# Rows of 64 columns padded to 65 in the products, two norms' split halves and the recurrence's logarithm

**Profiler page.** One profiled execution on the slowest core, in us unless ns is written; L12 is line 12 of the kernel. 1 busy time (PEld: TensorE's weight loads), 2 busy tenths in 40 slices (PEclk: granted clock), 3 DMA queues, 4 the chain that ended last, 5 costly groups with the idle time before them and its releaser, 6 DMA issues.

```text
span 489.3 us, 5531 instructions
## 1 busy us (share of the span) xinstructions
PE 385.2 (79%) x1642; PEld 213.6 (44%) x1642; DVE 357.5 (73%) x680; ACT 316.2 (65%) x522; POOL 215.2 (44%) x214
## 2 busy tenths in 40 slices
PE   1560637596827899979998899899899999997891
PEld 1230314252414456446644554454564564454531
DVE  4499987979887897997969868882998772852200
ACT  2255575875664669876787769668737866837542
POOL 1145444505493248442942493456356162354201
PEclk9955557779576999988998999999999999999695
DMA  7300000000000000000000000000000000001101
GB/s 224 117 21 0 21 1 24 0 21 0 1 1 22 0 1 0 2 0 23 22 1 1 1 1 22 2 0 21 1 1 1 1 21 0 1 0 23 23 0 43
DMA packets 10349, 8.18 MB, mean 17 GB/s; under 512 B 832, under 2 KB 9808, under 8 KB 10192
## 3 DMA queue, kind: packets, MB, share of 16 engines
q1 hardware_dynamic: 10320, 7.83, 5.8%
HBM read 5.73 MB, written 2.10 MB: 16 GB/s over the span
## 4 chain that ended last, share of the span: by engine, by line
PE 44%; DVE 12%; ACT 6%; issue 5%; POOL 3%; POOLq 0%; DVEq 0%; ACTq 0%
PE p L1276 8%; PE p L1265 8%; PE p L1234 5%; PE p L1190 3%; PE p L1267 3%; DVE prod L970 3%; PE p L1196 2%; PE p L1118 2%; PE p L1215 2%; POOL prod L426 2%; ACT L484 2%; PE p L1137 2%; PE p L1242 2%; DVE xltok L826 1%; PE p L1207 1%
## 5 line engine op out<-in xcount | busy, mean ns | idle before, releaser
L484 ACT ACT_TABLE_LOAD x65 | 83.4, 1283 | 1.9 <-PEq L1475 0.7
L426 POOL TENSOR_TENSOR prod<-prod 128x512 f32<-128x512 f32 (+1 forms) x48 | 73.2, 1539 | 22.5 <-DVE prod L1009 20.9
L1265 PE MATMUL p<-h,w 128*128 128x512 f32 x192 | 65.7, 478 | 2.2 <-ACT unmask L667 0.9
L674 ACT ACTIVATE he<-p,vec 128x512 f32<-128x512 f32 x64 | 42.8, 685 | 37.1 <-PE p L1276 25.6
L1276 PE MATMUL p<-he,wt 128*128 128x512 f32 x128 | 63.4, 600 | 0.3 <-ACT he L674 0.3
L1009 DVE TENSOR_TENSOR prod<-p,kv 128x512 f32<-128x512 f32 x64 | 40.1, 682 | 7.1 <-PE p L1234 7.0
L970 DVE TENSOR_TENSOR prod<-p,kv 128x1024 f32<-128x1024 f32 x32 | 37.2, 1215 | 8.8 <-ACT kv L634 8.8
L1265 PEld LDWEIGHTS p<-h,w 128*128 128x128 f32 x192 | 38.1, 204 | 11.5 <-issue 5.4
L1118 PE MATMUL p<-cst,xltok 128*128 128x128 f32 x32 | 7.8, 390 | 42.3 <-DVE ztok L828 42.3
L1234 PE MATMUL p<-attn,spread 128*128 128x512 f32 x128 | 40.7, 452 | 0.0
L1196 PE MATMUL p<-kk,wt 128*128 128x512 f32 x64 | 32.4, 606 | 0.0
(11 more groups left out here) (198 smaller groups left out, 893.5 us busy)
## 6 DMA issues: line engine op xcount, KB each, us to landing
xtok<-x SPq DMA_DIRECT2D x16, 128.0 KB, 2.9
out<-otok SPq DMA_DIRECT2D x16, 128.0 KB, 2.5
prod<-setup_only SPq DMA_DIRECT2D x1, 1536.0 KB, 8.3
wt<-weights SPq DMA_DIRECT2D x1, 576.0 KB, 8.3
wt<-weights SPq DMA_DIRECT2D x1, 256.0 KB, 3.7
pen<-penalty_rows SPq DMA_DIRECT2D x1, 256.0 KB, 10.1
cst<-consts SPq DMA_DIRECT2D x1, 197.5 KB, 3.0
wt<-weights SPq DMA_DIRECT2D x1, 196.0 KB, 5.1
```

Source lines behind the costliest of these rows:

```text
L426: g.tensor_tensor(a, a, b, ALU.add).then_inc(s_add, 1)
L484: a.preload_act_table_set(functions)
L674: a.activation(he[:, e % 2, :], ps("pre", 8 * j + e)[:, :], ACT.Gelu, bias=V(f"be{e}")).then_inc(s_he, 1)
L1265: t.matmul(ps("pre", 8 * j + e)[:, :], w1[:, wp, e * C:e * C + C], h2[:, hp, :], start=(wp + hp == 0), stop=False)
```

**Timings so far.**

| what | value |
|---|---|
| median of 3 runs | 491.72 us |
| the profiled execution, timed by itself | 491.11 us |
| its span in the trace | 489.3 us |
| mean granted TensorE clock | 0.881 |
| TensorE busy | 385.2 us (79%) |
| VectorE busy | 357.5 us (73%) |
| ScalarE busy | 316.2 us (65%) |
| GpSimd busy | 215.2 us (44%) |
| the chain that ended last, by engine | TensorE 44%, VectorE 12%, ScalarE 6%, issue 5%, GpSimd 3% |
| of it the adds of the products (L426) | 2% |
| the adds of the products on GpSimd | 48 of them, 73.2 us |
| single-pass matmuls that read xg2 or h2 (L1190, L1265, L1274) | 96, 192 and 16 of them |

**Computes.**

```python
# recurrence over time, log-sum-exp stabilised
ww = w + bb
p = jnp.maximum(ww, kk)
e1 = jnp.exp(ww - p)
e2 = jnp.exp(kk - p)
aa = e1 * aa + e2 * vv
bb = p + jnp.log(e1 + e2 + WKV_EPS)
...
# channel mix
xn = _layernorm(x, g2, b2)
kk = xn @ W_cm
...
# attention over the 8 sequences of a step, 16 heads of 8 channels
scores = jnp.einsum('tbhd,sbhd->bhts', q, k) * scale
attn = jax.nn.softmax(scores, axis=-1)
ctx = jnp.einsum('bhts,sbhd->tbhd', attn, v).reshape(T, B, C)
attn_out = ctx @ out_w.T + out_b
h = _layernorm(x + attn_out, ln1_g, ln1_b)
...
# experts
for e in range(E):
    he = jax.nn.gelu(flat @ w1[e].T + b1[e], approximate=False)
    oe = he @ w2[e].T + b2[e]
    out = jnp.where((assign == e)[:, None], oe, out)
return _layernorm(h + moe_out, ln2_g, ln2_b)
```

**Modification.** Each row of 64 columns gets one unused column behind it in the tiles prod (products), xg2 and h2 (split halves), and the tile bbx, whose rows had 64 columns and a carry, goes from 65 to 66 columns a row. All readers and writers address the same 64 (or 65) columns of a row as before. The lists of steps and the waits are unchanged. The setup data that is loaded over prod goes through the same flat view, 8 columns longer for each block of 512.

```diff
-        bbx = sb("bbx", [128, B, TC + 1])
+        bbx = sb("bbx", [128, B, TC + 2])
...
-        xg2 = sb("xg2", [128, 2, N], F32R)
+        xg2 = sb("xg2", [128, 2, B, TC + 1], F32R)
...
-        prod = sb("prod", [128, B, N])
-        boot = prod[:, :, :].rearrange("p s n -> p (s n)")
+        prod = sb("prod", [128, B, B, TC + 1])
+        boot = prod[:, :, :, :].rearrange("p s b t -> p (s b t)")
...
-        h2 = sb("h2", [128, 2, N], F32R)
+        h2 = sb("h2", [128, 2, B, TC + 1], F32R)
...
             def tm_bb(n):
-                g.tensor_tensor(bbx[:, :, :], bbx[:, :, :], mx[:, :, :], ALU.add).then_inc(s_bb, 1)
+                g.tensor_tensor(bbx[:, :, 0:TC + 1], bbx[:, :, 0:TC + 1], mx[:, :, :], ALU.add).then_inc(s_bb, 1)
...
             def cm_xlo(j):
-                g.tensor_tensor(xg2[:, 1, :], xg[:, :], xg2[:, 0, :], ALU.subtract).then_inc(s_xlo, 1)
+                g.tensor_tensor(xg2[:, 1, :, 0:TC], v3(xg[:, :]), xg2[:, 0, :, 0:TC], ALU.subtract).then_inc(s_xlo, 1)
...
-                    a, b = prod[:, 2 * step, :], prod[:, 2 * step + 1, :]
+                    a, b = prod[:, 2 * step, :, 0:TC], prod[:, 2 * step + 1, :, 0:TC]
-                    p4 = prod[:, :, :].rearrange("p (u w) n -> p u w n", w=4)
-                    a, b = p4[:, :, 0, :], p4[:, :, 2, :]
+                    p4 = prod[:, :, :, :].rearrange("p (u w) b t -> p u w b t", w=4)
+                    a, b = p4[:, :, 0, :, 0:TC], p4[:, :, 2, :, 0:TC]
-                    a, b = prod[:, 0, :], prod[:, 4, :]
+                    a, b = prod[:, 0, :, 0:TC], prod[:, 4, :, 0:TC]
...
             def at_hlo(j):
-                g.tensor_tensor(h2[:, 1, :], h[:, :], h2[:, 0, :], ALU.subtract).then_inc(s_hlo, 1)
+                g.tensor_tensor(h2[:, 1, :, 0:TC], v3(h[:, :]), h2[:, 0, :, 0:TC], ALU.subtract).then_inc(s_hlo, 1)
...
-                a.activation(bbx[:, :, :], dx[:, :, :], ACT.Ln).then_inc(s_lnd, 1)
+                a.activation(bbx[:, :, 0:TC + 1], dx[:, :, :], ACT.Ln).then_inc(s_lnd, 1)
...
-                a.activation(xg2[:, 0, :], xn[:, :], ACT.Identity, scale=V("g2"), bias=V("b2")).then_inc(s_xhi, 1)
+                a.activation(xg2[:, 0, :, 0:TC], v3(xn[:, :]), ACT.Identity, scale=V("g2"), bias=V("b2")).then_inc(s_xhi, 1)
...
             def at_hhi(j):
-                a.activation(h2[:, 0, :], y4[:, :], ACT.Identity, scale=V("g3"), bias=V("b3")).then_inc(s_hhi, 1)
+                a.activation(h2[:, 0, :, 0:TC], v3(y4[:, :]), ACT.Identity, scale=V("g3"), bias=V("b3")).then_inc(s_hhi, 1)
...
-                v.tensor_tensor(prod[:, 2 * i:2 * i + 2, :].rearrange("p s (b t) -> p s b t", b=B), q, k,
+                v.tensor_tensor(prod[:, 2 * i:2 * i + 2, :, 0:TC], q, k,
...
-                v.tensor_tensor(v3(prod[:, s, :]), v3(ps("ex", 8 * j + s)[:, :]), val, ALU.mult).then_inc(s_pv, 1)
+                v.tensor_tensor(prod[:, s, :, 0:TC], v3(ps("ex", 8 * j + s)[:, :]), val, ALU.mult).then_inc(s_pv, 1)
...
-                    ins = t.matmul(ps("hid", 4 * j + f)[:, :], wcm2[:, wp, f * C:f * C + C], xg2[:, xp, :], start=(wp + xp == 0),
+                    ins = t.matmul(v3(ps("hid", 4 * j + f)[:, :]), wcm2[:, wp, f * C:f * C + C], xg2[:, xp, :, 0:TC], start=(wp + xp == 0),
...
-                        ins = t.matmul(ps("sc", j)[32 * i:32 * i + 32, :],
+                        ins = t.matmul(v3(ps("sc", j)[32 * i:32 * i + 32, :]),
-                                       prod[:, 2 * i + odd, :], start=(odd == 0), stop=(odd == 1))
+                                       prod[:, 2 * i + odd, :, 0:TC], start=(odd == 0), stop=(odd == 1))
...
-                t.matmul(ps("out", j)[:, :], wt[:, W_OUT:W_OUT + C], prod[:, 0, :], start=True, stop=True).then_inc(s_ops, 1)
+                t.matmul(v3(ps("out", j)[:, :]), wt[:, W_OUT:W_OUT + C], prod[:, 0, :, 0:TC], start=True, stop=True).then_inc(s_ops, 1)
...
-                    t.matmul(ps("pre", 8 * j + e)[:, :], w1[:, wp, e * C:e * C + C], h2[:, hp, :], start=(wp + hp == 0),
+                    t.matmul(v3(ps("pre", 8 * j + e)[:, :]), w1[:, wp, e * C:e * C + C], h2[:, hp, :, 0:TC], start=(wp + hp == 0),
...
-                        t.matmul(ps("moe", j)[:, :], centre_r[:, :], h2[:, part, :], start=(part == 0), stop=False)
+                        t.matmul(v3(ps("moe", j)[:, :]), centre_r[:, :], h2[:, part, :, 0:TC], start=(part == 0), stop=False)
```

**Estimate beforehand.** TensorE was taken to bound the kernel, with 44% of the chain; 491.7 us less 0.5 from GpSimd, nothing from the other engines, gave about 491.2, pulled to 491.0 by the spread of repeats; 8 times in 10 between 487.8 and 493.6.

**After the run.** Change in run time: +0.47%.

The changed kernel takes 493.23 us (median of 13 runs, 491.53 to 495.35) against 490.61 us (13 runs, 489.06 to 492.24): ratio 1.0047, 95% interval 1.0029 to 1.0066. It is slower by half a per cent; the ratios and their intervals go by the means of the runs. The profiled execution has a span of 492.4 us against 489.3, and a mean granted clock of 0.875 against 0.881.

The account below looks back on a forecast made before the run.

Parts of the forecast that it names:

- TensorE's cost of reading padded rows: TensorE matmuls reading padded rows: nothing added, from 0.87 us on interrupted x2 rows against 0.86 us contiguous.
- The strongest way to slower: 304 single-pass matmuls with padded moving rows, 10% more on 0.23 us each: 7 us, 498 us; over 1% slower had chance 0.07.
- The predicted gain of 0.5 us from GpSimd: GpSimd's low halves and logarithm additions save 2.4 us, of which at most a fifth lies on the chain: 0.5 us.
- the adds of the products as unchanged: GpSimd's 48 adds of products: both inputs in rows of 65, 2080 bytes apart, as in bx; no change.
- a gain of 0.1 us on each low half: GpSimd's low halves of both norms become the mixed case of row lengths: 0.1 us gained each, 16 times.
- The sum: GpSimd's time: low halves 0.1 us 16 times, logarithm addition perhaps 0.1 us 8 times; 2.4 us gained.
- the gain of the addition: GpSimd's addition to the logarithm, rows of 66 against 65: perhaps 0.1 us gained, 8 times.
- The forecast that the time stays within 1%: Whole kernel: time within 1% of the kernel before, chance 0.81; faster by over 1% 0.12, slower 0.07.
- the reading that the padded products change nothing: Padded products: GpSimd's 48 adds unchanged, VectorE's writes at the speed of their PSUM input, so nothing added.

**Why the direction was wrong, and what cost the time.**

The cause. Padding the split halves made 304 single-pass matmuls slower by 5 to 8 ns each (medians 397 to 402 ns in the experts, 393 to 400 in the channel mix), 1.76 us of TensorE's time, on the engine that holds 46% of the chain of the changed kernel. Three of them and an unpadded one came every 942 ns instead of 927. With only the halves padded the kernel took 1.0032 times the kernel before (1.0010 to 1.0055); with everything padded but the halves, 0.9994 (0.9975 to 1.0013). The whole change measured 1.0047 (1.0029 to 1.0066).

The step that failed. The prediction set TensorE's cost of reading padded rows at nothing, because a matmul over interrupted rows of x2 took 0.87 us and one over a contiguous tile 0.86 us. Both are on plain 32-bit data and are recorded as two instructions. That is another kind of matmul: after the change the score matmuls on padded products had a median of 592 ns as before, while the single-pass ones rose by 5 to 8 ns. No row of the kernel before showed a single-pass matmul on interrupted rows. The rows were also too coarse: the 0.01 us that was read as nothing is as large as what came, and by medians those two had 600 and 592 ns an instruction. The strongest way to slower named just this mechanism, but took 10% of 0.23 us for each matmul, 7 us in all; measured were 5 to 8 ns, 2 to 3% of 0.23 us, and 1.0047 for the kernel. The predicted gain of 0.5 us from GpSimd, a fifth of 2.4 us, had no row behind its fifth and did not come. The time of 493.23 us lies inside the range of 487.8 to 493.6, but on the other side of the kernel before.

What makes such a row cost. It is mostly where it starts, not that there is a gap. Behind each 64 columns one unused column gave 402 ns, sixteen gave 395 ns and four, with the rest of the change left in, 397 ns; before it was 397 ns. With rows of 8 columns and one unused column it was 424 ns, with four unused ones 402 ns. Rows of 65 or 9 columns start off a multiple of 16 bytes three times out of four, rows of 80, 68 or 12 never. Whether a multiple of 8 bytes would do was not tried. The Trainium skill, SBUF — State Buffer, section Door 1: The DMA port swizzle, says that this memory has lines of 16 bytes and that going over to a new one has a price; by that, a row that starts inside a line needs one line more. The runs agree in sign (424 against 402 ns for the same 64 rows); the 5 ns that 64 well-placed rows still cost were not looked into. 

How 5 to 8 ns become the loss. In the profiled executions, 492.4 us against 489.3, the changed kernel is 0.43 us late at 260 us, 2.06 at 269, 2.34 at 445 and 3.1 at the end. The 0.43 us are not surely the matmuls': the traces with only products and logarithm padded, and with sixteen unused columns in the halves, were 0.61 and 0.38 us late there. Between 269 and 445 us, at the same clock, 0.28 us were added, and 2.6 us with rows of 8 and one unused column, where all the matmuls together had 8.5 us more; so a good part of the added matmul time was absorbed by waits. The largest part, 1.63 us, came at one place: TensorE had been busy 1.28 of 3.40 us, in both kernels, the clock fell to 1.2 GHz at about 260.2 us, and it was at 2.4 GHz again by 263.6 before, but only by 267 after; the attention's centring took 2.00 us instead of 1.06. The last 0.8 us came from 445 us on, where the half-clock stretch was 13.7 us instead of 10.2. Most of the profiled loss thus lies at these two places.

Lateness alone does not bring the longer stretches. With only products and logarithm padded the router started at 260.01 us, and with rows of 8 and four unused columns in h2 at 260.07, both later than the 259.83 of the changed kernel, and both had the short stretches. With the whole change but four unused columns in the halves it started early, at 257.68, with matmuls at 397 ns, and had the long ones. What tells the eight traces apart is where the fall met the work. In four (the kernel before and the two that started late among them) the clock fell 0.63 to 0.93 us after the router's first matmul had started, and it came back after 3.4 us; in the other four (the whole change, the halves alone, rows of 8 with one unused column, and the whole change with four) it fell between 0.43 us after that start and 0.23 us before it, and came back after 6.8 us. By these traces a shift of a few tenths of a microsecond, as slower matmuls can give, is enough for the long stretch, but other differences between executions are enough too; no run moved the start by itself.

Of the six runs with only the halves padded, four took 491.57 to 492.14 us, by their mean 0.8 us above the kernel before, and two took 494.30 and 494.41, 3.2 us above it. With the whole change, the five runs at a mean clock of 0.882 to 0.889 had a mean of 492.6 us and the eight at 0.875 to 0.879 one of 493.6, against 490.9 before. The mean clock does not name the runs with long stretches: the kernel before at 0.875 took 491.08. With rows of 8 in both halves, 8.5 us more on these matmuls gave 6.4 us more in all, the clock's part included. So the slower matmuls are what the loss needs, part of it passes through the clock, and how the average divides between the two stays open.

GpSimd was read rightly for what was looked at: the prediction took the adds of the products as unchanged, and a gain of 0.1 us on each low half. Two inputs whose rows agree stayed slow (adds of the products 1288 to 1291 ns), two whose rows differ became faster (low half of h 1288 to 1194, addition to the logarithm 1292 to 1201). The sum left out dl, the operation that reads the logarithm's tile next, whose inputs agreed in row length before and differed in start, and which rose from 1099 to 1188 ns. It takes back the gain of the addition, and neither showed in the time: 0.9994 with the products and the logarithm padded. The gain on the low halves, 0.1 us sixteen times on an engine that is busy 44% of the span, did not make up for TensorE: the kernel with only the halves padded has that gain and is slower.

The forecast that the time stays within 1%, and the reading that the padded products change nothing, held.

**What to carry to other kernels.**

A tile that TensorE streams in single passes should start each of its rows on a multiple of 16 bytes: pad rows of 64 by four 32-bit columns, not by one, or not at all. Padding that helps one reader has to be priced at every reader of the tile, most of all at the engine that sets the end, and a matmul on plain 32-bit data is no measure for one on split data. A few nanoseconds on each of 300 matmuls count where TensorE carries the chain, while 0.1 us on each of 24 GpSimd instructions, mostly off it, did not show. And a difference of some tenths of a microsecond can change where the clock's fall meets the work, so two profiled executions alone do not show what a change costs.

**What the runs showed of the hardware.**

GpSimd's two-input operations over 512 columns had levels that follow how the rows of the two inputs lie to each other. Inputs 2048 or 2080 bytes, or a multiple of that, apart in rows of the same length: medians of 1280 to 1291 ns. Rows of 64 against rows of 65: 1178 ns (bvx by vv), and 1194 ns for the low half of h once it was padded; sixteen unused columns instead of one brought that back to 1296. The shortest were inputs in rows of 65 that are shifted against each other: 1038 ns (ax, one tile against itself, a column on) and 1099 ns (dl), which one more column in one of the two raised to 1188.

Single-pass matmuls over 512 columns: 397 ns contiguous, 402 in eight rows that start off 16 bytes, 395 in eight rows that start on it, 424 in 64 rows that start off it, 402 in 64 rows that start on it (medians of the experts' ones; 397 in eight rows of 68). Two-instruction matmuls on plain 32-bit data did not change with the padding (592 ns).

The clock: for the same kernel text but for a few columns of padding, the same fall at about 260 us lasted 3.4 us in four traces and 6.8 in four. Across a long one the work became 1.5 to 1.6 us later than across a short one.
